# Attention over sixteen heads: each head's score rows in a partition quadrant of their own, and the score products issued in pairs

## The chip, the core and the metric

The kernel runs on one core of a Trainium2 chip. The metric is the device time of one launch in microseconds (us). A core has five engines that run side by side and meet only at semaphores: TensorE (PE in the profile, PEld for the loading of its weights), VectorE (DVE), ScalarE (ACT), GpSimd (POOL) and SyncE (SP, which here only issues transfers). Each engine works its instructions off in program order.

## The reference

A block of three layers over x of shape (8, 512, 128): half a mixture-of-experts layer, full attention, and half a mixture-of-experts layer again. Only the attention is changed:

```python
def _L0_attn_ref(x, Wq, bq, Wk, bk, Wv, bv, Wo, bo):
    D_MODEL = 128
    NUM_HEADS = 16
    HEAD_DIM = D_MODEL // NUM_HEADS          # 8
    Q = heads(x @ Wq + bq); K = heads(x @ Wk + bk); V = heads(x @ Wv + bv)
    scores = jnp.einsum('bhqd,bhkd->bhqk', Q, K) * scale
    attn = jax.nn.softmax(scores, axis=-1)
    ctx = jnp.einsum('bhqk,bhkd->bhqd', attn, V)
    ctx = ctx.transpose(0, 2, 1, 3).reshape(B, S, D_MODEL)
    return ctx @ Wo + bo

x = x + 0.5 * _L0_ffn_ref(_layernorm(x, axis=-1), ...)
x = x + _L0_attn_ref(_layernorm(x, axis=-1), ...)
x = x + 0.5 * _L0_ffn_ref(_layernorm(x, axis=-1), ...)
```

There are 8 batches of 512 tokens, 16 heads of 8 elements.

## The kernel before

The kernel runs in stages: routing and the shared expert of the first layer, 24 expert blocks, the attention, and the same again for the third layer. The semaphores named below with `_att` belong to the attention.

**The score operands.** Queries and keys are split into a rounded part and a remainder (`qk_hi`, `qk_lo`), so that a head takes 3 x 8 = 24 rows (`HK`) of the contraction. SP writes these rows to DRAM (`q_stacks`, `k_stacks`, lines 1236) and reads them back as stacks. Four heads (`R`) make a group, and four groups (`G`) a batch. A group's query stack `q_st` (it lies in the buffer `xb`) holds the four heads' 24 rows one under another: 96 rows, and then 32 more. Its product would mix the heads, so each head has a key stack `k_st[:, g, r, :]` (in the buffer `xT`) of its own, 128 rows of which all but the head's 24 are zero, save two rows of ones that add the row maximum. GpSimd clears these stacks with four memsets (line 807) in the stage of the experts. SP loads a group's stacks with six transfers (`stack`, lines 1212 to 1218): 96 query rows, 32 zero rows, and 24 key rows for each head.

**The two score products.** For every head and every 128 queries, `scores` (line 920) makes a 128x512 score tile, and VectorE takes the negative maximum of each row, two tiles at a time (`maxima`, line 1086). The maxima of a group are transposed and SP copies them into rows 96 to 127 of `q_st` (line 1225, one transfer a group). Then `scores_t` (line 931) makes the transposed tile with the maximum already subtracted, ScalarE takes its exponential (`prob`, line 1023), and `context` (line 943) multiplies four such tiles by V. `context` writes each head to 32 partitions of its own of one bank, as four products of 128x32 weights; they are in full fp32, so each is two instructions in the trace.

**The order.** A round is one batch, 64 steps `s` (`STEPS`), here called 16 quarters of four steps. At each step PE issues one `scores_t`. `scores` runs 32 steps ahead. `context` of the last four tiles comes at the second step of a quarter. Every second or third step has one auxiliary product from the table `MISC` behind it, all in bank 7: the transposes and projections of the batches around this one. `scores_t(s)` waits until the exponential of step `s - 2` is taken, since it has two banks; `context` waits for the same one. A pair of score tiles waits for the maxima of the pair two before it, since there are four banks. In `round_`, line 1000 says which score products follow which step:

```python
for j in {0: (s - 1,), 1: (), 2: (s - 2,), 3: (s - 2, s - 1)}[s % 4]:
    ahead, of = entry_ahead(t, j)
    if exists(ahead, BATCH):
        scores(ahead, of)
```

VectorE takes the maxima at `s % 4` of 3 and 0 (line 1169). At the kernel's start SP writes the zero block to DRAM (line 1283) and 2 MB of empty rows (line 1285); GpSimd's first scatter of tokens (line 769) waits for both (`pads_in`).

Of the kernel before, what the change touches and what calls it, by code (L numbers as in the profile page):

```python
# [27 lines left out]
P = 128  # L28
# [26 lines left out]
def macaron(nc, x_in, Wq, bq, Wk, bk, Wv, bv, Wo, bo, Wg, W1, b1, W2, b2, Ws1, bs1, Ws2, bs2, out):  # L55
# [32 lines left out]
    q_dram, k_dram = [[nc.dram_tensor(f"{n}_stacks_{par}", (H, HK, SEQ), F32, kind="Internal").ap()  # L88
                       for par in range(2)] for n in ("q", "k")]
    zero_dram = nc.dram_tensor("zeros", (P - R * HK, SEQ), F32, kind="Internal").ap()  # L90

    ctx = ExitStack()
    with ctx:
# [71 lines left out]

        q_st = xb
        k_st = xT[:, :, :].rearrange("p (g r) n -> p g r n", r=R)
        MAX_ROW = R * HK
# [39 lines left out]
        qk_out = sem("qk_out"); stack_const = sem("stack_const")  # L208
# [553 lines left out]
        def pool_scatter(pool, f, b, rows):  # L762
            s = rt[f]
            if f == 0 and b == 0:
                pool.wait_ge(pads_in, 32)
# [14 lines left out]
        def pool_blocks(pool, s, count):  # L780
# [14 lines left out]
            def body(k, par, half):  # L795
# [4 lines left out]
                if s is ex[0] and isinstance(k, int) and k < count:  # L800

                    if k == 0:
                        pool.wait_ge(sh[0]["h_ps"], FC * NSH)
                    if k in (2, 3):
                        return
                    g = k if k < 2 else k - count + 4
                    pool.memset(k_st[:, g, :, :].bitcast(F32), 0.0).then_inc(at["init"], 1)

                    if g == 1:
                        pool.memset(v_st[:, :, :, :, :], 0.0).then_inc(at["init"], 1)  # L810
                    if g == 3:
                        pool.wait_ge(at["init"], 4)
                        pool.memset(v_st[:, :, :, :, HD], 1.0).then_inc(at["init"], 1)
# [98 lines left out]
        def pe_attention(pe):  # L912
            def scores(b, j):

                g, qt, r = j // (QT * R), j // R % QT, j % R
                if j % (QT * R) == 0:
                    pe.wait_ge(stack_in[g % 2], 16 * (R + 2) * (G // 2 * b + g // 2 + 1))
                if j % 2 == 0:
                    wait(pe, at["s_read"], STEPS // 2 * b + j // 2 - 1)
                mm = pe.matmul(bank[:, S_BANK + j % 4, :], q_st[:, g, qt * P:(qt + 1) * P], k_st[:, g, r, :],  # L920
                               start=True, stop=True)
# [72 lines left out]
            def round_(t, par, half):  # L994
                for s in range(STEPS):
# [4 lines left out]
                    for j in {0: (s - 1,), 1: (), 2: (s - 2,), 3: (s - 2, s - 1)}[s % 4]:  # L1000
# [10 lines left out]
            pe.wait_ge(stack_const, 16 * STACK_CONSTS)  # L1011
# [5 lines left out]
        STACK_CONSTS = R  # L1017
# [388 lines left out]
```

## Time and profile before

| | us |
|---|---|
| median of 3 runs | 1141.47 (1139.04 to 1261.47) |
| the profiled execution, span | 1140.7 |
| PE busy | 976.6 (86%) |
| DVE busy | 865.0 (76%) |
| ACT busy | 718.0 (63%) |
| POOL busy | 451.5 (40%) |
| attention, first to last exponential | 377.3 to 872.9 |

The profiled execution has the span of the median run to within 1 us. A busy share says little here: matmuls are pipelined, and one that is shown as 0.39 us long can be followed by the next after 0.23 us. So what PE really does is read from the starts of its products in a timeline. "Idle before" names the event that ended an engine's idle time.

### The profile page before, as it was taken

Reading aid. Unit: us, or ns where it says so; the run is one execution under the profiler, and the core shown is the slowest. Engines: PE = TensorE matmul, PEld = TensorE weight load, DVE = VectorE, ACT = ScalarE, POOL = GpSimd, SP = SyncE. Lnnn points to the kernel's source line nnn. Section 1 sums busy time; section 2 is a strip of 40 time slices with the busy share of each in tenths; the row PEclk is TensorE's granted clock in tenths of the full one; section 3 lists DMA queues with packets and bytes.
Section 4 is the critical chain, followed back from the end, with each engine's and each line's share of the span. In section 5 each row is a group of like instructions: output and inputs, shape, how many; then the busy total and the mean of one; then the engine's idle time right before and its main releaser. Section 6 shows DMA issues by size and latency. Waiting matters only on the chain. (4 is left out here: it accounts for less than half of the span.)

```text
span 1140.7 us, 19415 instructions
## 1 busy us (share of the span) xinstructions
PE 976.6 (86%) x4928; PEld 635.5 (56%) x4928; DVE 865.0 (76%) x1967; ACT 718.0 (63%) x1252; POOL 451.5 (40%) x453
## 2 busy tenths in 40 slices
PE   1699689999525999999999899999997589999995
PEld 1577467777403444555554445555543467777774
DVE  3687589999525877888797678878872579999858
ACT  0266468888411466666666476766665368888874
POOL 2777358888820000100311112130302617888840
PEclk9999889999856899999999899999999689999998
DMA  6113344555113313031412204131100344545325
GB/s 182 40 48 124 109 115 151 150 156 164 48 58 97 108 34 101 24 108 34 126 32 66 83 23 120 34 108 34 53 3 20 113 138 149 150 148 159 114 82 173
DMA packets 88897, 107.68 MB, mean 94 GB/s; under 512 B 14777, under 2 KB 53817, under 8 KB 88825
## 3 DMA queue, kind: packets, MB, share of 16 engines
q1 hardware_dynamic: 78584, 85.74, 25.7%
q0 software_dynamic: 10240, 21.12, 5.5%
q8 instruction: 27, 0.44, 0.2%
q14 instruction: 46, 0.37, 0.1%
HBM read 63.99 MB, written 42.24 MB: 93 GB/s over the span
## 5 line engine op out<-in xcount | busy, mean ns | idle before, releaser
L1023 ACT ACTIVATE sb_probs<-banks 128x512 f32<-128x512 f32 x512 | 289.6, 598 | 168.0 <-PE banks L931 159.3
L1086 DVE TENSOR_REDUCE sb_nmax<-banks 128x2 f32<-128x1024 f32 x256 | 305.2, 1217 | 28.7 <-PE banks L920 22.6
L931 PE MATMUL banks<-sb_xb,sb_xT 128*128 128x512 f32 x512 | 236.6, 464 | 7.6 <-ACT sb_probs L1023 6.3
L792 POOL DMA_INDIRECT expert_rows<-sb_y_rows,sb_result_i x192 | 204.9, 1067 | 52.4 <-issue 52.0
L920 PE MATMUL banks<-sb_xT,sb_xb 128*128 128x512 f32 x512 | 197.3, 426 | 21.5 <-DVE sb_nmax L1086 20.4
L703 DVE TENSOR_TENSOR sb_h_lo<-banks,sb_h_hi 128x512 fp32r<-128x512 f32 x256 | 170.5, 686 | 46.3 <-ACT sb_h_hi L406 44.9
L931 PEld LDWEIGHTS banks<-sb_xb,sb_xT 128*128 128x128 f32 x512 | 97.5, 191 | 155.3 <-ACT sb_probs L1023 136.2
L406 ACT ACTIVATE sb_h_hi<-banks 128x512 fp32r<-128x512 f32 x256 | 153.6, 600 | 15.5 <-PE banks L294 3.1
L467 POOL TENSOR_SCALAR sb_vare<-sb_mv 128x4 f32<-128x4 f32 x24 | 6.1, 254 | 364.6 <-DVE sb_mv L460 364.5
L400 ACT ACTIVATE banks<-banks,sb_b_col 128x512 f32<-128x512 f32 x192 | 127.6, 665 | 32.9 <-PE banks L294 20.0
L943 PE MATMUL banks<-sb_probs,sb_v_st 128*32 128x512 f32 x1024 | 138.2, 612 | 6.2 <-ACT sb_ctx_raw L1028 3.9
L920 PEld LDWEIGHTS banks<-sb_xT,sb_xb 128*128 128x128 f32 x512 | 100.9, 200 | 56.1 <-DVE sb_nmax L1086 35.3
L769 POOL DMA_INDIRECT sorted_rows<-sb_y_rows,sb_row_i x64 | 62.5, 976 | 97.4 <-DVE sb_row_i L538 80.2
L292 PE MATMUL banks<-sb_xb,sb_w_hi 128*128 128x512 f32 x192 | 89.7, 467 | 11.9 <-DVE sb_w_lo L687 5.5
L783 POOL TENSOR_TENSOR sb_w_lo<-sb_w_raw,sb_w_hi 128x512 fp32r<-128x512 f32 x48 | 62.4, 1299 | 56.5 <-DVE sb_w_hi L693 55.6
L293 PE MATMUL banks<-sb_xb,sb_w_hi 128*128 128x512 f32 x192 | 77.5, 404 | 0.0
L294 PE MATMUL banks<-sb_xb,sb_w_lo 128*128 128x512 f32 x192 | 77.2, 402 | 0.0
L292 PE MATMUL banks<-sb_h_hi,sb_w_hi 128*128 128x512 f32 x192 | 76.2, 397 | 0.6 <-POOL sb_w_lo L783 0.6
L294 PE MATMUL banks<-sb_h_hi,sb_w_lo 128*128 128x512 f32 x192 | 75.8, 395 | 0.0
L293 PE MATMUL banks<-sb_h_lo,sb_w_hi 128*128 128x512 f32 x192 | 75.3, 392 | 0.0
L769 POOL DMA_INDIRECT sorted_rows<-sb_xn,sb_row_i x64 | 62.5, 977 | 24.1 <-issue 17.9
L400 ACT ACTIVATE banks<-banks,sb_bs_col 128x512 f32<-128x512 f32 x64 | 42.4, 662 | 26.0 <-PE banks L294 25.7
(169 smaller groups left out, 1567.9 us busy)
## 6 DMA issues: line engine op xcount, KB each, us to landing
sb_w_raw<-in_L_ffn_W_dram SPq DMA_DIRECT2D x96, 256.0 KB
sb_x_rows<-sorted_rows SPq DMA_DIRECT2D x48, 260.0 KB
sb_picked<-expert_rows SPq DMA_DIRECT2D x16, 512.0 KB, 4.8
sb_xb<-q_stacks SPq DMA_DIRECT2D x32, 192.0 KB
sb_xT<-k_stacks SPq DMA_DIRECT2D x128, 48.0 KB
sorted_rows<-sb_no_tokens SPq DMA_DIRECT2D x16, 260.0 KB, 2.8
q_stacks<-sb_qk_hi SPq DMA_DIRECT2D x14, 256.0 KB
k_stacks<-sb_qk_hi SPq DMA_DIRECT2D x14, 256.0 KB
```

Source lines behind the costliest of these rows:

```text
L292: pe.matmul(o, wh, xh, start=first, stop=False)
L293: pe.matmul(o, wh, xl, start=False, stop=False)
L294: return pe.matmul(o, wl, xh, start=False, stop=last)
L400: act.activation(bank[:, H_BANK + c, :], bank[:, H_BANK + c, :], ACT.Relu, bias=bias)\
L406: act.activation(h_hi[:, c, :], bank[:, H_BANK + c, :], ACT.Copy).then_inc(s["h_hi"], 1)
L703: dve.tensor_tensor(h_lo[:, c, :], bank[:, H_BANK + c, :], h_hi[:, c, :].bitcast(F32), ALU.subtract)\
L792: pool.indirect_dma_start(ys, bass.IndirectOffsetOnAxis(ap=result_i[:, par, j:j + 1], axis=0), y_rows[:, par, j, 0:D], None).then_inc(s["s ...
L920: mm = pe.matmul(bank[:, S_BANK + j % 4, :], q_st[:, g, qt * P:(qt + 1) * P], k_st[:, g, r, :], start=True, stop=True)
L931: pe.matmul(bank[:, ST_BANK + s % 2, :], k_st[:, g, r, kt * P:(kt + 1) * P], q_st[:, g, :], start=True, stop=True).then_inc(at["st_ps"], 1)
L943: mm = pe.matmul(heads(bank, r, RP)[:, CTX_BANK, :], v_st[:, par, kt, g * R + r, :], probs[:, (R * q + r) % RING, :], start=kt == 0, stop= ...
L1023: act.activation(probs[:, s % RING, :], bank[:, ST_BANK + s % 2, :], ACT.Exp).then_inc(at["probs"], 1)
L1086: dve.tensor_reduce(nmax[:, g % 2, r - 1:r + 1, qt], bank[:, slot2:slot2 + 2, :], AX.X, ALU.max, negate=True).then_inc(at["s_read"], 1)
```

## The change

Each head of a group gets 32 partitions (`RP`) of its own in both stacks: 24 rows of queries or keys, two rows for the maxima or the ones, and six that are unused. A score product takes only its head's 24 rows, its transposed one 26, from partition 32 r on. The key stacks need no zeros, so one key stack serves a group, and there is one transfer for the queries and one for the keys. The four memsets, the zero block and the transfers of ones go. Both DRAM tensors become 32 rows a head, and their last 8 rows are written once at the start (four transfers of 256 KB, `PADS`). The maxima now take four transfers a group. Two score products stand together behind the second and the fourth step of a quarter, and VectorE's maxima move to those steps.

```diff
-    q_dram, k_dram = [[nc.dram_tensor(f"{n}_stacks_{par}", (H, HK, SEQ), F32, kind="Internal").ap()
+    q_dram, k_dram = [[nc.dram_tensor(f"{n}_stacks_{par}", (H, RP, SEQ), F32, kind="Internal").ap()
...
-        k_st = xT[:, :, :].rearrange("p (g r) n -> p g r n", r=R)
-        MAX_ROW = R * HK
+        k_st = xT[:, 0:G, :]
+        HM = HK + 2
...
-                pool.wait_ge(pads_in, 32)
+                pool.wait_ge(pads_in, 16 * PADS)
...
-                    g = k if k < 2 else k - count + 4
-                    pool.memset(k_st[:, g, :, :].bitcast(F32), 0.0).then_inc(at["init"], 1)
...
-                    pe.wait_ge(stack_in[g % 2], 16 * (R + 2) * (G // 2 * b + g // 2 + 1))
+                    pe.wait_ge(stack_in[g % 2], 16 * 2 * (G // 2 * b + g // 2 + 1))
...
-                mm = pe.matmul(bank[:, S_BANK + j % 4, :], q_st[:, g, qt * P:(qt + 1) * P], k_st[:, g, r, :],
-                               start=True, stop=True)
+                mm = pe.matmul(bank[:, S_BANK + j % 4, :], heads(q_st, r, HK)[:, g, qt * P:(qt + 1) * P],
+                               heads(k_st, r, HK)[:, g, :], start=True, stop=True)
...
-                    pe.wait_ge(nmax_in[g % 2], 16 * (G // 2 * b + g // 2 + 1))
+                    pe.wait_ge(nmax_in[g % 2], 16 * R * (G // 2 * b + g // 2 + 1))
...
-                pe.matmul(bank[:, ST_BANK + s % 2, :], k_st[:, g, r, kt * P:(kt + 1) * P],
-                          q_st[:, g, :], start=True, stop=True).then_inc(at["st_ps"], 1)
+                pe.matmul(bank[:, ST_BANK + s % 2, :], heads(k_st, r, HM)[:, g, kt * P:(kt + 1) * P],
+                          heads(q_st, r, HM)[:, g, :], start=True, stop=True).then_inc(at["st_ps"], 1)
...
-                    for j in {0: (s - 1,), 1: (), 2: (s - 2,), 3: (s - 2, s - 1)}[s % 4]:
+                    for j in {0: (), 1: (s - 1, s), 2: (), 3: (s - 1, s)}[s % 4]:
...
-                    if s % 4 in (0, 3):
-                        j = s - 1 if s % 4 == 0 else s - 2
+                    if s % 2:
+                        j = s
...
-                for r in range(R):
-                    sp.dma_start(k_st[HK * r:HK * (r + 1), g, r, :].bitcast(F32), k_dram[par][R * g + r])\
+                for st, of in ((q_st, q_dram), (k_st, k_dram)):
+                    sp.dma_start(st[:, g, :].bitcast(F32), of[par][R * g:R * (g + 1)].rearrange("r x n -> (r x) n"))\
                       .then_inc(stack_in[g % 2], 16)
...
-                sp.dma_start(q_st[MAX_ROW:MAX_ROW + 2 * R, g, :].bitcast(F32), nmaxT[:, :].bitcast(F32))\
-                  .then_inc(nmax_in[g % 2], 16)
+                for r in range(R):
+                    sp.dma_start(q_st[RP * r + HK:RP * r + HM, g, :].bitcast(F32),
+                                 nmaxT[2 * QT * r:2 * QT * (r + 1), :].bitcast(F32)).then_inc(nmax_in[g % 2], 16)
...
-            sp.dma_start(zero_dram, probs[MAX_ROW:P, 0, :]).then_inc(pads_in, 16)
+            for par in range(2):
+                for of, value in ((q_dram, 0), (k_dram, 4)):
+                    sp.dma_start(of[par][:, HK:RP, :], probs[:, value, :]).then_inc(pads_in, 16)
```

On TensorE, one quarter in the middle of a round, before the change. L920 is a score product, L931 a transposed one, L943 the context products, L970 the transposes of a finished context (an auxiliary product). The names in brackets are the semaphores waited for.

```order
L943 MATMUL banks<-sb_probs,sb_v_st 32x512 [waits probs_att]
L943 MATMUL banks<-sb_probs,sb_v_st 32x512 x3
L931 MATMUL banks<-sb_xb,sb_xT 128x512 [waits probs_att]
L920 MATMUL banks<-sb_xT,sb_xb 128x512 [waits s_read_att]
L970 MATMUL banks<-sb_ident,sb_ctx_raw 128x128 [waits ctx_raw_att,nmaxT_att]
L970 MATMUL banks<-sb_ident,sb_ctx_raw 128x128 x3
L931 MATMUL banks<-sb_xb,sb_xT 128x512 [waits probs_att]
L920 MATMUL banks<-sb_xT,sb_xb 128x512
L920 MATMUL banks<-sb_xT,sb_xb 128x512 [waits s_read_att]
L931 MATMUL banks<-sb_xb,sb_xT 128x512 [waits probs_att]
L920 MATMUL banks<-sb_xT,sb_xb 128x512
```

The same place of the changed kernel (L912, L923, L935 and L962 are its lines for the same four).

```order
L912 MATMUL banks<-sb_xT,sb_xb 128x512 [waits s_read_att]
L912 MATMUL banks<-sb_xT,sb_xb 128x512
L935 MATMUL banks<-sb_probs,sb_v_st 32x512 [waits probs_att]
L935 MATMUL banks<-sb_probs,sb_v_st 32x512 x3
L923 MATMUL banks<-sb_xb,sb_xT 128x512 [waits probs_att]
L962 MATMUL banks<-sb_ident,sb_ctx_raw 128x128 [waits ctx_raw_att,nmaxT_att]
L962 MATMUL banks<-sb_ident,sb_ctx_raw 128x128 x3
L923 MATMUL banks<-sb_xb,sb_xT 128x512 [waits probs_att]
L912 MATMUL banks<-sb_xT,sb_xb 128x512 [waits s_read_att]
L912 MATMUL banks<-sb_xT,sb_xb 128x512
```

A pair of score products now stands ahead of the context, and no score product stands between the third step's transposed product and the auxiliary one behind it.

On GpSimd, the end of the first layer's experts, before: L783 prepares weights, L792 scatters an expert block's rows.

```order
L807 MEMSET sb_xT 128x2048
L783 TENSOR_TENSOR sb_w_lo<-sb_w_raw,sb_w_hi 128x512
L792 DMA expert_rows<-sb_y_rows,sb_result_i 9217x128 x4
L807 MEMSET sb_xT 128x2048
L813 MEMSET sb_v_st 128x128
L792 DMA expert_rows<-sb_y_rows,sb_result_i 9217x128 x12
```

And there after the change:

```order
L783 TENSOR_TENSOR sb_w_lo<-sb_w_raw,sb_w_hi 128x512
L792 DMA expert_rows<-sb_y_rows,sb_result_i 9217x128 x16
```

Three memsets have left this place; that of V's ones now comes in the third expert block.

## Rows read from the trace of the kernel before

**Rows 1.** Windows: length, busy us of PE, PEld, DVE, ACT, POOL, clock, DMA share, GB/s

```profile
400.00:500.00 100.00, 93.87 (x491) 48.60 (x484) 76.66 (x125) 66.22 (x121) 5.10 (x6) 0.98 0.21 63
...
847.60:872.90 25.30, 22.61 (x124) 8.41 (x122) 6.67 (x26) 18.26 (x34) 8.20 (x10) 1.00 0.06 18
```

**Rows 2.** PE's timeline, two quarters in round 6: start, length, line

```profile
801.64 1.06 PE L943 MATMUL banks<-sb_probs,sb_v_st 128*32 128x512 f32 x8
...
802.97 0.39 PE L920 MATMUL banks<-sb_xT,sb_xb 128*128 128x512 f32 x1
803.20 0.39 PE L931 MATMUL banks<-sb_xb,sb_xT 128*128 128x512 f32 x1
...
804.45 0.40 PE L931 MATMUL banks<-sb_xb,sb_xT 128*128 128x512 f32 x1
804.78 1.07 PE L943 MATMUL banks<-sb_probs,sb_v_st 128*32 128x512 f32 x8
```

**Rows 3.** Timeline of PE and ACT in round 7, no score products left

```profile
851.26 1.07 PE L943 MATMUL banks<-sb_probs,sb_v_st 128*32 128x512 f32 x8
...
852.79 2.28 ACT L1023 ACTIVATE sb_probs<-banks 128x512 f32<-128x512 f32 x4 [0.70 <-PE banks L931]
...
853.44 0.99 PE L931 MATMUL banks<-sb_xb,sb_xT 128*128 128x512 f32 x2 [0.34 <-ACT sb_probs L1023]
...
854.36 1.06 PE L943 MATMUL banks<-sb_probs,sb_v_st 128*32 128x512 f32 x8
```

**Rows 4.** Exponentials in the second halves of rounds 5, 6 and 7 (32 each)

```profile
L1023 ACT ACTIVATE sb_probs<-banks x32: 589/597/621, 730.2 to 760.7; 128x512 f32<-128x512 f32 x32
L1023 ACT ACTIVATE sb_probs<-banks x32: 591/598/630, 791.4 to 817.9; 128x512 f32<-128x512 f32 x32
L1023 ACT ACTIVATE sb_probs<-banks x32: 591/597/630, 847.6 to 872.9; 128x512 f32<-128x512 f32 x32
```

**Rows 5.** Waits from 400 to 800 us: total, times, longest

```profile
PE banks L920 <- DVE sb_nmax L1086: 10.7, 15, 1.6
```

**Rows 6.** PE's timeline: a full-fp32 projection (L991), and the product after next

```profile
611.10 1.02 PE L991 MATMUL banks<-sb_xnT,sb_wk 128*128 128x512 f32 x2
...
612.19 0.62 PE L920 MATMUL banks<-sb_xT,sb_xb 128*128 128x512 f32 x2
```

**Rows 7.** GpSimd and SP at the end of the first layer's experts

```profile
293.56 1.83 POOL L807 MEMSET sb_xT<- 128x2048 f32 x1
...
301.98 1.83 POOL L807 MEMSET sb_xT<- 128x2048 f32 x1
303.72 0.34 POOL L813 MEMSET sb_v_st<- 128x128 f32 x1
...
318.05 0.96 POOL L792 DMA_INDIRECT expert_rows<-sb_y_rows,sb_result_i  x1 [0.30 <-issue]
```

**Rows 8.** SP's issues at the attention's start, and the first score product

```profile
346.02 1.61 SPq L1218 DMA_DIRECT2D sb_xT<-k_stacks  x4
...
349.45 1.65 PE L920 MATMUL banks<-sb_xT,sb_xb 128*128 128x512 f32 x3 [0.77 <-DMA sb_xT<-k_stacks]
```

**Rows 9.** Maxima's transfer, the next batch's loads, and who waits

```profile
371.02 0.71 SPq L1225 DMA_DIRECT2D sb_xb<-sb_nmaxT  x1
...
375.78 1.00 SPq L860 DMA_DIRECT2D sb_picked<-expert_rows  x1
...
382.93 0.62 DVE L756 SCALAR_TENSOR_TENSOR sb_X<-sb_picked,sb_gate,sb_X 128x128 f32<-128x128 f32 x2 [3.57 <-DMA sb_picked<-expert_rows]
```

**Rows 10.** Transfers of the first 35 us (size, us to landing), and the first scatter

```profile
sorted_rows<-sb_no_tokens SPq DMA_DIRECT2D x1, 2080.0 KB, 10.6
...
30.92 1.22 POOL L769 DMA_INDIRECT sorted_rows<-sb_xn,sb_row_i  x1 [5.45 <-DVE sb_row_i L538]
```

**Rows 11.** A window as in rows 1, and one product in it from PE's timeline

```profile
370.00:380.00 10.00, 9.41 (x20) 5.02 (x19) 8.44 (x10) 2.17 (x4) 0.00 (x0) 0.50 0.67 199
...
376.62 0.63 PE L931 MATMUL banks<-sb_xb,sb_xT 128*128 128x512 f32 x1
```

More of the change, by code:

```diff
@@ L86, in macaron @@
     HK = 3 * HD
-    q_dram, k_dram = [[nc.dram_tensor(f"{n}_stacks_{par}", (H, HK, SEQ), F32, kind="Internal").ap()
+    q_dram, k_dram = [[nc.dram_tensor(f"{n}_stacks_{par}", (H, RP, SEQ), F32, kind="Internal").ap()
                        for par in range(2)] for n in ("q", "k")]
-    zero_dram = nc.dram_tensor("zeros", (P - R * HK, SEQ), F32, kind="Internal").ap()
     ctx = ExitStack()
@@ L207, in macaron @@
         nmax_in = sem2("nmax_in")
-        qk_out = sem("qk_out"); stack_const = sem("stack_const")
+        qk_out = sem("qk_out")
         stack_in = sem2("stack_in")
@@ L799, in body @@
                     send(k - 3, 1 - par, half - 2 + par)
[L800 to L805, printed above, removed]
-                    g = k if k < 2 else k - count + 4
-                    pool.memset(k_st[:, g, :, :].bitcast(F32), 0.0).then_inc(at["init"], 1)
-                    if g == 1:
+                if s is ex[0] and isinstance(k, int):
+                    if k == 1:
                         pool.memset(v_st[:, :, :, :, :], 0.0).then_inc(at["init"], 1)
-                    if g == 3:
-                        pool.wait_ge(at["init"], 4)
+                    if k == 2:
+                        pool.wait_ge(at["init"], 1)
                         pool.memset(v_st[:, :, :, :, HD], 1.0).then_inc(at["init"], 1)
@@ L1009, in round_ @@
                         misc(t, par, s)
-            pe.wait_ge(stack_const, 16 * STACK_CONSTS)
             pe.wait_ge(ex[0]["rows"], 2 * NEX)
@@ L1016, in macaron @@
         QK_PARTS = 2 * 3
-        STACK_CONSTS = R
         def act_attention(act):
@@ L1113, in misc @@
                     dve.wait_ge(at["nmaxT_ps"], n + 1)
-                    wait(dve, nmax_in[1 - g % 2], 16 * (G // 2 * b + (g + 1) // 2))
+                    wait(dve, nmax_in[1 - g % 2], 16 * R * (G // 2 * b + (g + 1) // 2))
                     dve.tensor_copy(nmaxT[:, :], m[0:2 * R * QT, 0:P]).then_inc(at["nmaxT"], 1)
@@ L1211, in stack @@
                     sp.wait_ge(at["s_ps"], QT * R // 2 * (g - 2) + 1)
-                sp.dma_start(q_st[0:MAX_ROW, g, :].bitcast(F32),
-                             q_dram[par][R * g:R * (g + 1)].rearrange("r x n -> (r x) n")).then_inc(stack_in[g % 2], 16)
-                sp.dma_start(q_st[MAX_ROW:P, g, :].bitcast(F32),
-                             zero_dram)\
-                  .then_inc(stack_in[g % 2], 16)
-                for r in range(R):
-                    sp.dma_start(k_st[HK * r:HK * (r + 1), g, r, :].bitcast(F32), k_dram[par][R * g + r])\
+                for st, of in ((q_st, q_dram), (k_st, k_dram)):
+                    sp.dma_start(st[:, g, :].bitcast(F32), of[par][R * g:R * (g + 1)].rearrange("r x n -> (r x) n"))\
                       .then_inc(stack_in[g % 2], 16)
@@ L1256, in sp_attention @@
                 sp_pick(sp, 0, b, b)
-            sp.wait_ge(at["init"], G + 2)
-            for r in range(R):
-                row = MAX_ROW + 2 * r
-                sp.dma_start(k_st[row:row + 2, :, r, :].bitcast(F32), probs[0:2 * G, 4, :])\
-                  .then_inc(stack_const, 16)
             steps(sp, FIRST_ROUND, ROUNDS, LOOP[0], LOOP[1], round_)
@@ L1281, in _ @@
                 sp.dma_start(to, of, allow_slow_non_contiguous=True).then_inc(const_in, 16)
-            sp.wait_ge(dve_const, 1)
-            sp.dma_start(zero_dram, probs[MAX_ROW:P, 0, :]).then_inc(pads_in, 16)
+            sp.wait_ge(dve_const, 2)
+            for par in range(2):
+                for of, value in ((q_dram, 0), (k_dram, 4)):
+                    sp.dma_start(of[par][:, HK:RP, :], probs[:, value, :]).then_inc(pads_in, 16)
             sp.wait_ge(pool_const, POOL_CONSTS)
@@ L1287, in _ @@
               .then_inc(pads_in, 16)
-            sp.wait_ge(pads_in, 32)
+            sp.wait_ge(pads_in, 16 * PADS)
             sp_blocks(sp, ex[0], 0, NEX)
@@ L1358, in _ @@
             act.wait_ge(dve_const, DVE_CONSTS)
-            act.wait_ge(at["init"], G + 2)
+            act.wait_ge(at["init"], 2)
             act_attention(act)
@@ L1382 @@
 DVE_CONSTS = 10
+PADS = 5
 _INS = ["L0_attn_x", "L0_attn_Wq", "L0_attn_bq", "L0_attn_Wk", "L0_attn_bk", "L0_attn_Wv", "L0_attn_bv",
```

## The prediction

> **What bounds the kernel now.** I read three views: windows over the attention, PE's timeline of single quarters, and the waits. In the windows the clock is nearly full, and no engine's busy share alone explains the pace: in 100 us DVE is busy 77 and ACT 66 [rows 1]. PE shows 94, but that overstates it, so I go to the timeline.
>
> There one product follows the next after 803.20 - 802.97 = 0.23 us; call this one slot. A quarter with scores and a light auxiliary product runs from context to context in 804.78 - 801.64 = 3.14 us [rows 2]. A context costs more than its stream. The two passes of a full-fp32 product take 612.19 - 611.10 less a slot = 0.86 us, 0.43 each [rows 6], and the four heads' products run side by side, since all eight instructions last only 1.06 us. The next product but one starts at 802.97, so the next began at 802.74. That is 1.10 us after the context's start, 0.24 more than its 0.86. Ahead of it the gap is 804.78 - 804.45 = 0.33, 0.10 over a slot. So going into the quadrant products and out again costs 0.10 + 0.24 = 0.34 us. Eight slots, 0.86 and 0.34 make 3.04 of the 3.14 us: PE hardly pauses.
>
> But the last round has no score products, and its quarter takes nearly as long, 854.36 - 851.26 = 3.10 us: ACT takes four exponentials one behind the other from 852.79 to 855.07, and at 853.44 PE waits for the first of them [rows 3]. The loop there is context, transposed product, two exponentials one behind the other, transposed product, context. So two limits lie on top of one another: PE's stream, and this loop through PE and ACT. The halves of the last three rounds show the same: 30.5 us from first to last exponential with all work, 26.5 without the work of the batch two ahead, 25.3 without score products too [rows 4]. **Taking away every score product saves 1.2 us in some eight quarters, 0.15 us each.** That caps what cheaper score products can bring where the auxiliary work is light.
>
> **The change, part by part.** The sum is made for a full round (rounds 0 to 5) and set against the profiled span of 1140.7 us; the median is 1141.5.
>
> (a) The pair of score products now stands between the loop's transposed product and the context. Its first runs on other rows than the transposed product before it, so I take it as side by side with that one; the second uses the same rows and adds a slot. 16 quarters x 0.23 = +3.7 us. The context's four products run side by side, which speaks for this, though by columns rather than rows [rows 2]. Bounds: nothing, if the pair fell wholly into a pause, and two slots, 7.4 us, if quadrants of rows do not overlap.
>
> (b) Score products leave the loop elsewhere. Nine auxiliary products stand behind the third step of a quarter (logits, three turned contexts, the merged context and its projection, k, counts, the next layer's rows): one slot less ahead of each, 9 x 0.23 = -2.1. Three stand behind the fourth step (xT, q, one turn): before, five products lie between context and them; now two pairs that overlap, so three slots less, 3 x 0.69 = -2.1. The v product stands behind the first: -0.2. Together -4.4.
>
> (c) The maxima. Before, the last score product of one pair and the first of the next are neighbours, so PE reaches a pair's banks while DVE still reads them: 10.7 us of PE's idle in 400 us end with a maximum [rows 5], in 6.4 rounds, so 1.7 us a round. Now pairs come evenly, two steps apart. I take -1.7; bounds 0 and -1.7.
>
> (a) to (c): -2.4 a round, -14 over six rounds. The last two have little auxiliary work, so (a) and (b) about cancel: 0.
>
> (d) Auxiliary products use the whole array. If a product on a quadrant of rows is another arrangement of it, each of these products gets the 0.34 us of a visit, as the context has; the nearest row is the context's [rows 2]. Ten of them lie on the loop (3.4 us); xT and q are followed by ACT (0.2 each half-way); the four transposes of maxima fit for the most part beside an exponential (0.1 each). That is 4.0 us a round: 24 in six rounds and 4 in the last two, 28. The other bound is nothing. Some will hide behind waits for the exponential: I take two thirds, +19.
>
> The page TensorEngine Tiling (Array Packing) of the Trainium skill, Key Properties, says that changing the tiling mode, and not only the tile, drains the engine. By that rule (d) would be 28 and the time about 1152; without it the sum would be 1124. The trace agrees as far as the context's visits go.
>
> (e) GpSimd's end of the first experts. Two memsets of 1.83 us and one of 0.34 stand ahead of scatters that then run without a pause until 319 us [rows 7], and the attention waits for the last. About 0.4 us of the first were idle anyway: -3.5. The two earlier memsets were followed by pauses: 0.
>
> (f) The first stacks: four key transfers took 1.61 us to issue, and PE waited for the last [rows 8]; now one transfer follows the query's. -1.2.
>
> (g) The maxima's transfer becomes four. One takes SP 0.71 us, and the key transfers 0.40 each [rows 8, 9]: 1.2 to 2.1 us more. In the rounds they are issued seven us ahead of need (the first at 371.0, the first exponential at 377.3). Behind them queue the writes of the next stacks and, once, the load at 375.78 for which DVE waits at 382.93 [rows 9]: +1.5, once. SP's shorter stack loads pay it back in later rounds.
>
> (h) The start. The first scatter at 30.9 waits for the pads. The last of these was issued at 16.5 and landed 10.6 us later for 2080 KB [rows 10], so at 27.1. Three more issues and 960 KB more add an estimated 1.2 + 4.9 us at that rate: 33 at most, if all queue behind one another. I take +0.7; bounds 0 and 2.
>
> Sum: -14 + 19 - 3.5 - 1.2 + 1.5 + 0.7 = +2.5, so 1143 us: **within 2% of before** (about what a measurement of this kernel can tell from no change).
>
> **The rivals.**
> 1. Visits cost nothing: (d) falls away. 1140.7 - 14 - 2.5 = 1124. For it: a 32-column transpose follows a score product without a gap, so a small shape alone is no visit. Against it: the context's 0.34. Chance 0.27.
> 2. Slower: quadrants of rows do not overlap. (a) doubles to 7.4, the three products of (b) gain a slot instead of three; a full round stands at +2.7 in place of -2.4, +31 over six, and the last two get 16 more slots, +4. With (d) 1178, without it 1159; it decides (over 2%) once more than half of (d) is paid. Only the context's columns are shown to overlap. Chance 0.17.
> 3. The clock falls. PE would stream fewer columns and stand still longer. At 0.50 the product took 0.63 us in place of 0.39 [rows 11]; three products on the loop and 0.86 more for the context make 1.6 us a quarter, so a quarter of the 128 quarters at that level costs 50: 1193. Against it: from 847.6 to 872.9, where the score products are absent, the clock is 1.00 [rows 1]. Chance 0.06.
> 4. PE's stream was the only limit in the heavy quarters: two to four slots a quarter come out in 96 quarters, 45 to 88 us, less (d) and with (e): about 1095. Against it rows 4. Chance 0.12.
>
> The forecast keeps 0.38.
>
> The page TensorE: Matmul & The Clock Gate of the Trainium skill, Part 3, states that products on different groups of rows start about 4 ns apart and that four of them ran 3.07 times as fast. Rival 2 is what happens if this does not hold for these operands; no run here shows it yet.
>
> **From the chances to the numbers.** Faster by over 2% is under 1118.6: rival 4 and half of rival 1, 0.25. Slower is above 1164.3: rival 3, two thirds of rival 2 and the forecast's upper edge, 0.22. The rest is 0.53. The range takes in rival 1 with its gains (a) and (c) somewhat undercounted, and rival 2 with all its costs: 1108 to 1180.
>
> **What would show it.** Two score products (L912) starting within 0.05 us of each other, or the first of a pair with the transposed product before it, bears out (a); a regular 0.23 us between them is rival 2. A gap of about 0.1 and 0.24 us around the transposes L962 is (d); none is rival 1. Light quarters should grow from 3.14 to about 3.3 us, those with q and xT shrink. PE's idle behind the maxima should nearly vanish; the last scatter of the first experts should end 3.5 us earlier. The forecast is wrong if light quarters do not grow, or if the clock in the attention is below 0.9.

## The result, and the profile after

| | before | after |
|---|---|---|
| median, us | 1142.13 (4 runs, 1139.04 to 1261.47) | 1401.05 (4 runs, 1399.78 to 1403.22) |
| ratio | | 1.2302, 95% interval 1.2275 to 1.2328 |
| span of the profiled execution | 1140.7 | 1398.4 |
| attention, first to last exponential | 377.3 to 872.9: 495.6 | 363.4 to 1129.0: 765.6 |
| from there to the end | 267.8 | 269.4 |

The kernel after is 23% slower; 1143 us were forecast, in a range to 1180. The first exponential comes 13.9 us earlier than before, the attention takes 270.0 us longer, and the rest 1.6 us longer: 257.7 us together, the difference of the spans. So all that has to be explained lies between the first and the last exponential. Of the four runs before, the one of 1261.47 us counts as a slow one, and the ratio leaves it out.

The windows of the kernel after, with the columns of [rows 1]: three stretches of the attention, its end and the stage behind it.

```profile
400.00:500.00 100.00, 96.84 (x326) 35.47 (x319) 52.63 (x81) 43.07 (x78) 2.53 (x3) 0.50 0.14 43
...
700.00:800.00 100.00, 96.40 (x345) 36.65 (x346) 55.50 (x113) 42.83 (x77) 12.23 (x14) 0.52 0.17 49
...
1000.00:1129.00 129.00, 121.10 (x441) 43.83 (x441) 54.67 (x116) 57.47 (x106) 19.41 (x22) 0.53 0.07 22
1129.00:1162.00 33.00, 17.23 (x92) 13.18 (x93) 14.83 (x81) 3.64 (x7) 12.22 (x14) 0.50 0.15 52
1162.00:1398.00 236.00, 214.12 (x1013) 166.27 (x1012) 200.78 (x402) 188.47 (x319) 139.76 (x127) 0.98 0.45 141
```

Read the seventh value, the granted clock: 0.50, TensorE's lower level of 1.2 GHz, where [rows 1] had 0.98. The kernel before also enters the attention at 0.50 [rows 11], but shows 1.00 from 385 to 390 us; the kernel after stays at or near 0.50. Then read the first, PE's busy time: 96.84 of 100 us, more than the 93.87 of before. PE does not stand still more; it is slow all the time, and makes 326 products in this window instead of 491. Once the expert blocks run again, with products on 128 rows, the clock is at 0.98.

The costliest groups of the page: busy us in all and mean ns of one, then the idle time ahead of them and what ended it.

```profile
L1013 ACT ACTIVATE sb_probs<-banks 128x512 f32<-128x512 f32 x512 | 289.9, 597 | 411.7 <-PE banks L923 406.0
L1076 DVE TENSOR_REDUCE sb_nmax<-banks 128x2 f32<-128x1024 f32 x256 | 312.0, 1223 | 131.0 <-PE banks L912 129.2
```

ScalarE and VectorE need as long for one instruction as before (597 ns, compare [rows 4]), but ScalarE now stands idle for 406.0 us until a transposed product is there. The bound has moved from a balance of two limits to TensorE alone.

The timeline of one light quarter of PE, context to context:

```profile
699.94 1.94 PE L935 MATMUL banks<-sb_probs,sb_v_st 128*32 128x512 f32 x8
701.80 0.79 PE L923 MATMUL banks<-sb_xb,sb_xT 26*128 26x512 f32 x2
702.40 0.62 PE L912 MATMUL banks<-sb_xT,sb_xb 24*128 24x512 f32 x2
702.95 1.11 PE L980 MATMUL banks<-sb_ident,sb_x_rows 128*128 128x128 f32 x4
704.00 0.79 PE L923 MATMUL banks<-sb_xb,sb_xT 26*128 26x512 f32 x2
704.59 0.62 PE L912 MATMUL banks<-sb_xT,sb_xb 24*128 24x512 f32 x2
705.15 1.08 PE L935 MATMUL banks<-sb_probs,sb_v_st 128*32 128x512 f32 x4
```

It lasts 705.15 - 699.94 = 5.21 us. The quarter of 3.14 us in [rows 2] is not its like: it has no auxiliary product in it. The quarter of the kernel before with the same transposes (L988 there) lasts 532.18 - 528.71 = 3.47 us:

```profile
528.71 1.07 PE L943 MATMUL banks<-sb_probs,sb_v_st 128*32 128x512 f32 x8
...
530.96 0.60 PE L988 MATMUL banks<-sb_ident,sb_x_rows 128*128 128x128 f32 x4
...
532.18 1.06 PE L943 MATMUL banks<-sb_probs,sb_v_st 128*32 128x512 f32 x8
```

Two products that stand in one line lasted 0.62 us together, where one alone takes 0.62 or 0.63 at this clock [rows 11]: pairs on different rows do run side by side. The change does what it says, and the quarter is 1.74 us longer all the same.

### The profile page after: what moved, and what is told of

Its sections match the earlier page's. It is cut to its first block and busy times, and to the rows that moved or that the text cites. A ratio compares the mean times of both kernels' runs of the same rounds, so it can differ in the third digit from the quotient of the medians.

```text
span 1398.4 us, 19380 instructions
## 1 busy us (share of the span) xinstructions
PE 1230.4 (88%) x4928; PEld 654.1 (47%) x4928; DVE 877.7 (63%) x1967; ACT 721.7 (52%) x1252; POOL 444.3 (32%) x449
## 5 line engine op out<-in xcount | busy, mean ns | idle before, releaser
L1013 ACT ACTIVATE sb_probs<-banks 128x512 f32<-128x512 f32 x512 | 289.9, 597 | 411.7 <-PE banks L923 406.0
L1076 DVE TENSOR_REDUCE sb_nmax<-banks 128x2 f32<-128x1024 f32 x256 | 312.0, 1223 | 131.0 <-PE banks L912 129.2
L923 PE MATMUL banks<-sb_xb,sb_xT 26*128 26x512 f32 x512 | 290.2, 782 | 27.3 <-ACT sb_probs L1013 27.3
L923 PEld LDWEIGHTS banks<-sb_xb,sb_xT 26*128 26x128 f32 x512 | 111.3, 280 | 345.3 <-issue 226.5
L912 PE MATMUL banks<-sb_xT,sb_xb 24*128 24x512 f32 x512 | 258.3, 684 | 14.9 <-DVE sb_nmax L1076 14.9
L935 PE MATMUL banks<-sb_probs,sb_v_st 128*32 128x512 f32 x1024 | 245.1, 1050 | 1.9 <-ACT sb_ctx_raw L1018 1.3
L792 POOL DMA_INDIRECT expert_rows<-sb_y_rows,sb_result_i x192 | 204.9, 1067 | 52.7 <-issue 52.0
L912 PEld LDWEIGHTS banks<-sb_xT,sb_xb 24*128 24x128 f32 x512 | 107.2, 307 | 24.2 <-DVE sb_nmax L1076 23.3
L783 POOL TENSOR_TENSOR sb_w_lo<-sb_w_raw,sb_w_hi 128x512 fp32r<-128x512 f32 x48 | 62.5, 1303 | 53.7 <-DVE sb_w_hi L693 52.9
L935 PEld LDWEIGHTS banks<-sb_probs,sb_v_st 128*32 128x32 f32 x1024 | 25.8, 139 | 82.2 <-ACT sb_probs L1013 57.0
```

Source lines behind the costliest of these rows:

```text
L792: pool.indirect_dma_start(ys, bass.IndirectOffsetOnAxis(ap=result_i[:, par, j:j + 1], axis=0), y_rows[:, par, j, 0:D], None).then_inc(s["s ...
L912: mm = pe.matmul(bank[:, S_BANK + j % 4, :], heads(q_st, r, HK)[:, g, qt * P:(qt + 1) * P], heads(k_st, r, HK)[:, g, :], start=True, stop= ...
L923: pe.matmul(bank[:, ST_BANK + s % 2, :], heads(k_st, r, HM)[:, g, kt * P:(kt + 1) * P], heads(q_st, r, HM)[:, g, :], start=True, stop=True ...
L935: mm = pe.matmul(heads(bank, r, RP)[:, CTX_BANK, :], v_st[:, par, kt, g * R + r, :], probs[:, (R * q + r) % RING, :], start=kt == 0, stop= ...
L1013: act.activation(probs[:, s % RING, :], bank[:, ST_BANK + s % 2, :], ACT.Exp).then_inc(at["probs"], 1)
L1076: dve.tensor_reduce(nmax[:, g % 2, r - 1:r + 1, qt], bank[:, slot2:slot2 + 2, :], AX.X, ALU.max, negate=True).then_inc(at["s_read"], 1)
```

## The experiments

**The theory** after this profile: score products on 24 and 26 rows leave the clock at 0.50, whatever else the change brings. **The rivals:** the new order, the new transfers, the overlap of products, or the pauses where PE changes between a part of the array and the whole. Each run below takes one of these apart. Clocks are those of the window from first to last exponential, in the profiled run of each kernel. A value between 0.50 and 1.00 is the mean of stretches at the two levels.

### Order alone, and layout alone

The first run is the kernel before with only the two lines of the order changed; the second is the kernel after with these two lines put back.

```diff
-                    for j in {0: (s - 1,), 1: (), 2: (s - 2,), 3: (s - 2, s - 1)}[s % 4]:
+                    for j in {0: (), 1: (s - 1, s), 2: (), 3: (s - 1, s)}[s % 4]:
...
-                    if s % 4 in (0, 3):
-                        j = s - 1 if s % 4 == 0 else s - 2
+                    if s % 2:
+                        j = s
```

> The kernel before with only the new order: score products in pairs behind the second and fourth step, all on 128 rows. Theory A (products on few rows hold the clock at 1.2 GHz): the clock in the attention stays above 0.95, and the time is 1125 to 1150 us. Theory B (the pairs' spacing makes pauses in which the clock falls): a clock near 0.5 in the attention and about 1350 to 1400 us.

> The changed kernel with the old order of the score products and the maxima. Theory A (few rows): clock 0.5 in the attention, 1380 to 1430 us. Theory B (the order): clock above 0.95, 1110 to 1150 us.

Order alone: 1154.03 us, ratio 1.0133 (1.0105 to 1.0161), clock 0.99. Layout alone: 1300.61 us (1283.89 and 1317.32), clock 0.57. The window is that of the 1317.32 us run; over the whole kernel the clock was 0.73 in it and 0.76 in the other, against 0.93 to 0.94 in the runs of before made beside them. Both times lie outside what the rows' theory had expected: 4 us above its 1150, and 79 us below its 1380. The windows of the attention, order and then layout:

```profile
373.50:883.90 510.40, 485.33 (x2534) 240.92 (x2533) 387.08 (x769) 322.09 (x593) 73.22 (x85) 0.99 0.20 60
```

```profile
365.80:1045.50 679.70, 636.64 (x2533) 232.64 (x2533) 389.75 (x771) 327.74 (x593) 74.67 (x86) 0.57 0.16 49
```

The order costs 14.8 us of attention (510.4 against 495.6) and does not touch the clock. The low clock comes with the layout, and the new order makes it lower still, 0.51 in place of 0.57. PE's idle behind the maxima did shrink with the order, from 10.7 us [rows 5] to 4.3 in the same stretch, 400 to 800 us. The first line is of the kernel before, the other two are of the order-only run:

```profile
PE banks L931 <- ACT sb_probs L1023: 4.2, 1, 4.2
...
PE banks L931 <- ACT sb_probs L1023: 10.2, 18, 4.3
PE banks L920 <- DVE sb_nmax L1086: 4.3, 8, 1.3
```

PE's idle behind the exponentials grew by as much, from 4.2 to 10.2. A pair of score products now stands ahead of the context; that this pair makes the 14.8 us was not tested by itself.

The layout-only run has stretches at the full clock, as from 552.9 to 575.7 us, where the window shows 1.00. PE's timeline there shows what the layout does at that clock:

```profile
565.13 0.50 PE L923 MATMUL banks<-sb_xb,sb_xT 26*128 26x512 f32 x1
565.14 0.49 PE L912 MATMUL banks<-sb_xT,sb_xb 24*128 24x512 f32 x1
565.56 0.66 PE L962 MATMUL banks<-sb_ident,sb_ctx_raw 128*128 128x128 f32 x4
566.15 0.50 PE L923 MATMUL banks<-sb_xb,sb_xT 26*128 26x512 f32 x1
```

The same place in the kernel before:

```profile
525.67 0.39 PE L920 MATMUL banks<-sb_xT,sb_xb 128*128 128x512 f32 x1
525.90 0.60 PE L970 MATMUL banks<-sb_ident,sb_ctx_raw 128*128 128x128 f32 x4
526.25 0.48 PE L931 MATMUL banks<-sb_xb,sb_xT 128*128 128x512 f32 x1
```

A transposed product and a score product start within 0.01 us of each other. The visit of the auxiliary product takes 566.15 - 565.14 = 1.01 us from score product to next product, before 526.25 - 525.67 = 0.58. **A visit costs 0.43 us; 0.34 was predicted.**

The same stretch shows that the layout gains at the full clock. This is the quarter with the transposes of x_rows, in the layout-only run:

```profile
568.48 1.06 PE L935 MATMUL banks<-sb_probs,sb_v_st 128*32 128x512 f32 x8
...
570.14 0.66 PE L980 MATMUL banks<-sb_ident,sb_x_rows 128*128 128x128 f32 x4
...
571.57 1.07 PE L935 MATMUL banks<-sb_probs,sb_v_st 128*32 128x512 f32 x8
```

It lasts 3.09 us, where the kernel before took 3.47. The six quarters that end with the one of the q projection take 575.70 - 552.94 = 22.76 us, against 536.81 - 513.11 = 23.70 before. So in this stretch, in the old order, the overlap pays for the visits, with 0.94 us left over.

### The number of rows

Five runs keep the order and the transfers of the kernel after and change only which rows the score products read. In the first only the score products read all 128 rows, in the others the transposed ones too: 128, 96 and 72 rows from partition 0 on, or the half of 64 rows that the head lies in. More rows mix the heads of a group, so these kernels compute other scores with the same instructions. For all 128:

```diff
-                mm = pe.matmul(bank[:, S_BANK + j % 4, :], heads(q_st, r, HK)[:, g, qt * P:(qt + 1) * P],
-                               heads(k_st, r, HK)[:, g, :], start=True, stop=True)
+                mm = pe.matmul(bank[:, S_BANK + j % 4, :], q_st[:, g, qt * P:(qt + 1) * P],
+                               k_st[:, g, :], start=True, stop=True)
```

> The changed kernel with only the score products (not the transposed ones) reading all 128 rows, so the heads of a group are mixed in the maxima (other values, the same work elsewhere). If rows in use decide the clock, a third of the stream goes from 24 to 128 rows: I expect the clock in the attention back above 0.9 and 1140 to 1180 us. If the transposed products on 26 rows, or the overlap of their pairs, are enough to hold it down: clock below 0.7 and over 1280 us.

> The changed kernel, transfers and order untouched, but both score products read all 128 rows of the stacks, so the four heads of a group are mixed in every score (the values are another computation, the work of every engine otherwise the same). Theory A (few rows): clock above 0.95, 1115 to 1145 us. If the transfers or the waits around them were the cause: still about 1400 us.

> The changed kernel with every score product on 64 rows, two heads' data mixed (other values, the same work elsewhere); the two products of a pair share their rows, so they can't overlap. One quadrant so gave clock 0.50 and 1506 us, all four gave 0.97 and 1158 us. If the level follows the rows in use by degrees, half of them leave a mixed clock of 0.6 to 0.9 and 1200 to 1400 us; if one quadrant alone is special, clock above 0.95 and about 1160 us.

> The kernel after, but both score products read rows 0 to 71 of the stacks (three heads' rows at a time), so their values are another computation; order, transfers, columns and number of products are those of the kernel after. It tells rows in use from pauses where the array's arrangement changes. With 64 rows (1324 us, clock 0.70 in attention) the auxiliary products on 128 rows had a gap on either side; a product of 72 rows no longer fits into half of the array, so it should be placed as one on 128 rows is, with no such gap. Theory of the rows (the granted clock follows how many of the array's rows the score products use): 72 of 128 stays near 64, a clock of about 0.72 in attention and about 1300 us. Rival (the gaps at the changes of arrangement let the clock fall): without gaps the clock is that of the run with 128 rows, 0.97, and the time 1158 us.

> As the run with 72 rows (1193 us, clock 0.90 in attention), with 96 rows; other values than the reference's. Theory of the rows: the clock rises with them, between 0.90 and 0.97, and the time lies between 1193 and 1158 us, at about 1170. Rival (only the size of the part of the array counts, and 72 rows take the whole): the time is that of 72 rows, 1188 to 1200 us, and the difference to 128 rows comes from elsewhere.

| rows, score / transposed | median us | attention us | clock |
|---|---|---|---|
| 24 / 26 (after) | 1401.05 | 765.6 | 0.51 |
| 64 / 64 | 1324.00 | 689.6 | 0.70 |
| 128 / 26 | 1270.64 (1248.21 and 1293.06) | 609.9 | 0.87 |
| 72 / 72 | 1193.09 | 554.7 | 0.90 |
| 96 / 96 | 1165.67 | 530.5 | 0.95 |
| 128 / 128 | 1158.47 | 525.0 | 0.97 |

The median is that of all runs of a kernel, attention and clock are those of the profiled run; for 128 / 26 that is the run of 1248.21 us.

The windows of the attention with 64, 72 and 128 rows, one kernel each:

```profile
366.20:1055.80 689.60, 663.82 (x2533) 297.50 (x2533) 393.18 (x769) 329.73 (x594) 73.74 (x85) 0.70 0.16 48
```

```profile
364.50:919.20 554.70, 520.92 (x2534) 260.44 (x2533) 388.95 (x769) 322.78 (x593) 73.32 (x85) 0.90 0.19 60
```

```profile
366.00:891.00 525.00, 490.67 (x2534) 243.91 (x2533) 387.55 (x769) 322.54 (x594) 73.24 (x85) 0.97 0.20 63
```

As many instructions as after, the same transfers, the same columns: with 128 rows the attention is 240.6 us shorter (765.6 - 525.0), although its score products do not overlap. That is nearly the whole loss. Values don't explain it: in the kernel before, all but 26 of a key stack's 128 rows are zeros, and its clock is 0.98. What the change takes away is mostly rows of zeros. The 72-row expectation had put the clock near that of 64 rows (1300 us) by rows, or at 1158 us by the pauses; 1193 us lay between, and left the question open, since from 64 to 72 rows the changes of arrangement go away too. The 96 rows, with no such change either, came out between 72 and 128 as the rows' theory said. Two expectations missed: 128 / 128 took 13 us more than the 1145 us at most that were expected, and 128 / 26 had been put above 0.9 and at 1140 to 1180 us, where its two runs took 1248.21 and 1293.06.

The number of rows isn't all. In the kernel with 64 rows the same products run at either level: 0.50 from 400 to 500 us with 289 products, 0.99 from 880 to 980 us with 504. And from 64 to 72 rows the clock rises by 0.20, as much as from 26 to 64. What tips the level within one kernel, and how much of the low clock is due to few rows and how much to products placed in quadrants or halves, these runs leave open.

### Are the pauses at the changes the cause?

The kernel with 128 rows gets, ahead of every second pair, a short product on a quadrant: 16 visits a round to a part of the array.

```diff
+                if j % 4 == 2:
+                    pe.matmul(bank[:, S_BANK + j % 4, 0:64], heads(q_st, r, HK)[:, g, qt * P:(qt + 1) * P],
+                              heads(k_st, r, HK)[:, g, 0:64], start=True, stop=True)
```

> The kernel after with both score products on all 128 rows (other values than the reference's, 1158 us, clock 0.97 in attention), and ahead of every second pair of scores one product of 24 rows and 64 columns in a quadrant, which is written over at once: 16 visits a round to a part of the array, about as many as the kernel after makes the other way round. Theory of the rows: the added products are short, the rest keep all rows, so the clock stays near 0.97; each visit costs its gaps, some 0.46 us at full clock as read in the layout-only trace plus 0.03 us of stream, so at most 16 x 8 x 0.5 = 63 us more where nothing covers them: 1160 to 1220 us. Rival (the pauses at the changes hold the clock down): the clock falls to 0.5 to 0.7 and the time to 1300 us or more.

```profile
365.40:911.60 546.20, 520.41 (x2654) 265.92 (x2653) 387.48 (x769) 324.17 (x593) 73.25 (x85) 0.96 0.20 60
```

1180.67 us, clock 0.96. Among products on all rows, such pauses do not bring the clock down; they cost time of their own, 1180.67 - 1158.47 = 22.2 us for 128 visits or 0.17 us each, so more than half of the 0.43 us was covered. As the only cause this rival is out. Whether visits weigh more where most products are short was not tried.

### Overlap, and full-row products between

All products in the first quadrant, so that no two run side by side:

```diff
+                mm = pe.matmul(bank[:, S_BANK + j % 4, :], heads(q_st, 0, HK)[:, g, qt * P:(qt + 1) * P],
+                               heads(k_st, 0, HK)[:, g, :], start=True, stop=True)
```

> The changed kernel with every head's score products taken from the first quadrant (24 and 26 rows as before, the first head's data each time), so that neighbours can't overlap. Theory A1 (the number of rows counts): clock 0.5 still, 1400 to 1500 us. Theory A2 (the overlap leaves PE streaming for too small a share of the time): clock above 0.95, 1120 to 1180 us.

1506.19 us, ratio 1.3216 (1.3123 to 1.3309), clock 0.50. Overlap is not the cause. Two score products on one line last 1.05 us together here, 0.62 in the kernel after. The overlap is worth 105.1 us at this clock (1506.19 - 1401.05).

This run and the one with 128 rows have no overlap among score products, so they show what few rows cost without it: the attention takes 876.1 us here and 525.0 there, 351.1 us more. That holds the low clock and the visits. The overlap gives 110.5 us of it back (876.1 - 765.6), which leaves the 240.6.

Then two attempts to raise the clock and keep the layout: one product on 128 rows, written over at once, ahead of each pair of scores (in the new order), or ahead of every second pair (in the old order).

```diff
+                if j % 2 == 0:
+                    pe.matmul(bank[:, S_BANK + j % 4, :], q_st[:, g, qt * P:(qt + 1) * P],
+                              k_st[:, g, :], start=True, stop=True)
```

> The changed kernel with one more product on all 128 rows ahead of each pair of score products, into the bank that the pair's first then overwrites. If rows in use decide the clock, 32 such products a round bring it above 0.95 in the attention: 1140 to 1175 us, though PE does more. If the pairs' overlap or the changes between arrangements hold it down, it stays near 0.5 and the time goes to 1440 us or more.

> The changed layout with the old order of score products, and one product on all 128 rows a quarter, ahead of the third score product and into its bank. Without it this layout had clock 0.57 in the attention and 1284 to 1317 us, with stretches at full clock in which a light quarter took 2.95 us. If the added rows keep the clock above 0.95: 1110 to 1140 us, so as fast as the kernel before or faster. If one is too little: clock 0.6 to 0.9, 1170 to 1280 us.

The first: 1550.11 us, ratio 1.3613, the attention 912.9 us at 0.51. The second: 1299.76 us (1281.78 to 1336.64) at 0.63, against 1300.61 at 0.57 without it. A few full-row products between many short-row ones either bring nothing or pay for themselves only. The rows' theory had expected more than 0.95 and at most 1175 us of the first, more than 0.95 and at most 1140 us of the second. The first result is what had been expected if overlap or the changes of arrangement hold the clock down; each of these has a run of its own against it, but both together, with few rows, do not. With 64 full-row products a round in place of short ones (128 / 26 rows) the clock was 0.87, with 32 added ones 0.51.

### The memsets and the late load

What the profile of before offered without any change of layout: move the memsets into a pause of GpSimd ahead of the first expert block, and issue the load of the expert rows ahead of the parts' transfers.

```diff
+            if s is ex[0]:
+                pool.memset(v_st[:, :, :, :, :], 0.0).then_inc(at["init"], 1)
...
+                pool.wait_ge(sh[0]["h_ps"], FC * NSH)
+                for g in range(G):
...
+                if exists(t + 1, BATCH) and (not isinstance(t, int) or t >= 1):
+                    parts(t + 1, 1 - par)
...
-                if exists(t + 2, BATCH):
+                if isinstance(t, int) and t < 0:
```

> The kernel before with one edit: GpSimd's memsets of the key stacks and of the value stack stand ahead of its first expert block (where it waits some 10 us for the first weights) and no longer at blocks 0, 1 and the last two. It measures term (e) alone. By the prediction's term the last expert scatter comes 3.5 us earlier and the kernel takes 1138 us. By what the two traces show since (the kernel after has its last expert scatter 9.7 us and its first probability 13.9 us earlier than before, of which the shorter first stacks are a part) it is worth 8 to 12 us: 1130 to 1134 us. Rival: the memsets only move and hold up the first block: no change, 1142 us.

> The kernel before with the memsets moved as in the run above and, from round 1 on, the load of the expert rows issued ahead of the transfers of the query and key parts and no longer behind them. VectorE waits 11.7 us in five places for that load in the trace before. If those waits are on the path, the time is that of the memsets' run less 5 to 10 us: 1122 to 1128 us. Rival: VectorE has slack there or the parts now come late: the same as with the memsets alone, 1130 to 1134 us.

> The kernel after with both score products on all 128 rows (other values than the reference's, as in the earlier run of 1158 us) and the load of the expert rows issued ahead of the parts. That run's VectorE waited 23.4 us for this load, against 11.7 us in the kernel before; the theory says that the four maxima issues a group on SP, and the parts behind them, delay it. If so, most of the 23.4 us goes and the time falls by 12 to 20 us, to 1138 to 1146 us. Rival: the load's lateness is covered: 1155 to 1160 us.

Memsets alone: 1128.78 us, ratio 0.9908 (0.9879 to 0.9937). GpSimd's timeline, here of the kernel with both edits, shows them where it had waited 10.88 us before:

```profile
116.62 3.53 POOL L802 MEMSET sb_v_st<- 128x4096 f32 x1
120.20 0.31 POOL L804 MEMSET sb_v_st<- 128x128 f32 x1
120.37 7.44 POOL L807 MEMSET sb_xT<- 128x2048 f32 x4
128.33 1.27 POOL L783 TENSOR_TENSOR sb_w_lo<-sb_w_raw,sb_w_hi 128x512 fp32r<-128x512 f32 x1 [0.52 <-DVE sb_w_hi L693]
```

Both edits: **1119.92 us, ratio 0.9839 (0.9811 to 0.9867)**, the fastest kernel of this study, 281 us faster than the one after. Of VectorE's 11.7 us of waiting for the load in five places, 3.4 in one place are left. The third run puts the early load into the kernel with 128 rows. VectorE's waits for the load in that kernel without it, and then with it (total, times, longest):

```profile
DVE sb_X L756 <- DMA sb_picked<-expert_rows: 30.4, 6, 7.0
```

```profile
DVE sb_X L756 <- DMA sb_picked<-expert_rows: 6.3, 1, 6.3
```

It fell from 1158.47 to 1140.92 us. SP's timeline says why the wait was there: the load is issued behind the six writes of the parts, the last of which are seen here.

```profile
700.73 2.02 SPq L1222 DMA_DIRECT2D k_stacks<-sb_qk_hi  x2
703.18 1.37 SPq L852 DMA_DIRECT2D sb_picked<-expert_rows  x1
```

At 711.20 VectorE goes on, after 5.80 us of waiting for it.

## Why the prediction was wrong, point by point

**The clock: this is the step that failed.** The forecast's sum has no term for the clock: it takes the attention to stay at the full level, where it ran at 0.51 from first to last exponential. Rival 3 had this outcome, and the wrong price and chance. It gave the fall 0.06 and let it cover a quarter of the 128 quarters, 50 us. It covered nearly all of them: 240.6 us between 26 and 128 rows in otherwise equal kernels, and 351.1 us where nothing overlaps in either. It also named the wrong reason, "PE would stream fewer columns and stand still longer": the columns were the same, and PE was busy 96.84 of 100 us. The row that I set against it, 847.6 to 872.9 us at 1.00 [rows 1], could not speak on the point. It lacked score products, but its transposed products were on all 128 rows, so it showed the clock with fewer products, never with products on fewer rows. No row of the trace of before had a stretch of short-row products, and such a cost should have been bounded from both sides, by the 0.63 us of [rows 11] in every quarter. The same sum at 1.6 us in all 128 quarters gives 205 us: 1143 + 205 = 1348 us as the range's upper end, still short of the measured 1401, but it would have shown the size of the risk. The 1.6 us were not far off: the quarter shown grew by 1.74.

The page TensorE: Matmul & The Clock Gate of the Trainium skill, Part 1, states that the clock is set by how busy the PE has been. By that rule, read as busy time, this attention would run at the full level. The trace differs: PE shows 96.84 us of 100 busy and a clock of 0.50, and the measurement decides.

**What bounds the kernel.** The quarter of 3.14 us that the prediction measures is said to hold a light auxiliary product. It holds none: eight score products and the context fill it. With the transposes of x_rows a quarter takes 3.47 us.

**(a) and (b), the order.** The overlap is as assumed, with starts within 0.01 us, and rival 2 is refuted. What (a) and (b) bring at the full clock with overlap was not isolated. Without overlap the order alone costs 14.8 us of attention; the working of rival 2 without (d) comes to 6 x 2.7 + 4 = 20 us against before.

**(c), the maxima.** Borne out in its direction: 4.3 us of PE's idle in 400 us in place of 10.7 in the order-only run. The order as a whole still cost time.

**(d), the visits.** Right in kind, low in size: 0.43 us each and not 0.34; 0.17 us each reached the end in the run that added them. The page TensorEngine Tiling (Array Packing) of the Trainium skill, Key Properties, says that changing the tiling mode drains TensorE, and the trace agrees: the gaps stand on both sides of L962 and are absent around L970. Rival 1, visits for nothing, is refuted.

**(e), the memsets.** 3.5 us predicted. Moving them, and V's two memsets with them, brings the median down by 9.3 us against the runs of before made beside it (1138.12 to 1128.78). From last token scatter to last expert scatter, the windows of before, then of the memsets' run:

```profile
118.70:319.00 200.30, 166.90 (x778) 128.92 (x776) 160.24 (x294) 143.14 (x242) 145.23 (x127) 0.92 0.42 127
```

```profile
115.70:305.60 189.90, 164.32 (x778) 126.73 (x775) 155.67 (x294) 142.89 (x242) 145.46 (x127) 0.95 0.44 134
```

10.4 us shorter. The memsets at the end are 4.0 us of it. The kernel after, which leaves V's long memset in the first blocks, needs 191.9 us for this stretch (117.4 to 309.3), 8.4 us less than before. So the term was too small. Whether the two memsets of the first blocks, put at nothing because GpSimd waits behind them, make up the rest is not shown: the clock is 0.95 in the memsets' run in place of 0.92, and the two were not separated.

**(f), the first stacks.** 1.2 us predicted. From the last expert scatter to the first exponential before took 377.3 - 319.0 = 58.3 us and the kernel after 363.4 - 309.3 = 54.1: 4.2 us less, of which the share of the stacks alone was not isolated.

**(g), the maxima's transfers.** Under-rated. The term said that SP's shorter stack loads pay the load's lateness back after one occurrence. The kernel with 128 rows has the order and the row count of the order-only run, and the new transfers: its attention takes 525.0 us against 510.4, 14.6 us more, where the term had 1.5. VectorE waits for the load 30.4 us in six places in it, and 13.7 us in five in the order-only run. Issuing the load earlier gives 17.5 us back; in the kernel before, with its memsets moved, the same edit gave 8.9 (1128.78 - 1119.92). The late load can explain much of the cost; whether the new transfers cost anything beyond it was not separated.

**(h), the start.** 0.7 us was taken, with 2 as the bound; nothing is to be seen. The first token scatter starts at 29.61 us, not later than before, and its wait ends with VectorE and not with the pads, as it did in [rows 10]:

```profile
29.61 1.22 POOL L769 DMA_INDIRECT sorted_rows<-sb_xn,sb_row_i  x1 [5.45 <-DVE sb_row_i L538]
```

So the added transfers stay hidden behind the routing.

## What to carry to other kernels

Before products on 128 rows are cut down to a few rows, ask what the granted clock will be with them: here 24 and 26 rows in place of 128 added 241 us to an attention of some 500 us, while all that the new layout saved ahead of the attention lies within the 13.9 us by which the first exponential came earlier. A stretch at full clock says something about a change only if its products have the shape that the change brings. And look in the trace for work that sits on a path beside an engine's pause: moving six memsets and one load brought 1.6% with no new layout.

## What the runs showed of the hardware that was not expected

- TensorE's granted clock in the attention was 0.51 with score products on 24 and 26 rows, 0.70 with 64, 0.90 with 72, 0.95 with 96 and 0.97 with 128, with PE shown busy 93 to 96% of the time in each of them. The kernel before, whose key stacks held 102 rows of zeros each, ran at 0.98.
- A transposed product on 26 rows and a score product on 24 others started within 0.01 us; running such pairs side by side was worth 105 us here, less than a third of the 351 us that the few rows cost without it.
- Going from products on quadrants of rows to four transposes on the whole array and back cost 0.43 us at the full clock; with that paid, six quarters took 22.76 us where the kernel before took 23.70.
